# Another order of the feed-forward tail of an attention and feed-forward layer, in half batches

## The diff under test

All of it lies in the tail, but for two things inside the last pair. The orders of all five engines are written out by hand, in steps of half a batch (512 tokens) for the projections, the squares, the gates and the second norm.

- k has a PSUM place of its own (`k_in`), which was the place of the turned sums. `tokens_in` holds the turned tokens and v.
- The sums of batch 2 are turned at the head of the tail into `gate_in` and copied to `y` by ScalarE (two more copies of 128x512). The sums of batch 3 are turned in halves into the two shared banks.
- Each norm of each batch has its own places for its moments, so the wait for the norm before goes away.
- The weights of the mix are worked out by VectorE in the last pair, and no longer in the tail. The moments of batch 1 and the norm of batch 0 stand ahead of the last pair's reciprocals and last two turned tiles on VectorE.
- TensorE has the feed-forward products of batches 0 and 1 ahead of the last pair's first output projection.
- The last norm is split into 6 tiles for ScalarE and 2 for VectorE (was 4 and 4), and the last batch is stored in two halves.

```diff
-        sums_in, tokens_in, gate_in = ps_s
+        k_in, tokens_in, gate_in = ps_s
...
@@ TensorE
-            def turn_sums(b):
+            def turn_sums():
+                pe.wait_ge(s_evac, SLOTS * ALL_PAIRS)
                 for c in range(2):
-                    pe.wait_ge(s_yadd[c], PAIRS * (b + 1))
-                    at_least(pe, f_x1[c], b)
-                for t in range(TILES):
-                    ins = turn(sums_in[:, t * P:(t + 1) * P], y[:, b * N + t * P:b * N + (t + 1) * P], ident[:, :])
-                ins.then_inc(f_yt, 1)
+                    pe.wait_ge(s_yadd[c], PAIRS * 3)
+                    for t in range(4 * c, 4 * c + 4):
+                        ins = turn(gate_in[:, t * P:(t + 1) * P], y[:, 2 * N + t * P:2 * N + (t + 1) * P], ident[:, :])
+                    ins.then_inc(f_sums, 1)
...
+            def project_k(b, c):
                 pe.wait_ge(f_wk, 2)
...
+                pe.wait_ge(f_x1c, 2 * b + c + 1)
+                at_least(pe, f_relu, 2 * (b - 1) + c + 1 if b > 0 else 0)
+                for n in range(2):
+                    ins = mm(k_in[:, c * HALF:(c + 1) * HALF], ffn_k[:, n, :],
+                             x1t[:, 1 - n + c * HALF:1 - n + (c + 1) * HALF], start=(n == 0), stop=(n == 1))
+                ins.then_inc(f_k, 1)
...
-            pe.wait_ge(s_evac, SLOTS * ALL_PAIRS)
+            turn_sums()
             project_out(LAST - 1, 1)
-            turn_normed(0)
+            turn_normed(0, 0)
+            turn_normed(0, 1)
+            project_k(0, 0)
+            project_k(0, 1)
+            turn_normed(1, 0)
+            turn_normed(1, 1)
+            project_r(0, 0)
+            project_v(0, 0)
+            project_k(1, 0)
+            project_r(0, 1)
             project_out(LAST, 0)
-            for b in range(B):
-                project_k(b)
-                if b == 2:
-                    turn_sums(3)
-                project_r(b)
-                if b == 0:
-                    values(LAST, 1, (2,))
-                project_v(b)
-                if b == 1:
-                    project_out(LAST, 1)
-                if b + 1 < B:
-                    turn_normed(b + 1)
-                if b == 0:
-                    turn_sums(2)
-                    values(LAST, 2, (3,))
+            values(LAST, 1, (2,))
+            project_r(1, 0)
+            project_v(0, 1)
+            project_k(1, 1)
+            values(LAST, 2, (3,))
+            turn_normed(2, 0)
+            turn_normed(2, 1)
+            project_r(1, 1)
+            project_out(LAST, 1)
+            turn_half(3, 0)
+            project_v(1, 0)
+            project_v(1, 1)
+            turn_half(3, 1)
+            project_k(2, 0)
+            project_r(2, 0)
+            project_k(2, 1)
+            turn_normed(3, 0)
+            turn_normed(3, 1)
+            project_r(2, 1)
+            project_k(3, 0)
+            project_v(2, 0)
+            project_k(3, 1)
+            project_v(2, 1)
+            project_r(3, 0)
+            project_r(3, 1)
+            project_v(3, 0)
+            project_v(3, 1)
@@ VectorE
+                    if p == LAST and t == 3:
+                        weights_of_mix()
                     if p == LAST and t == 4:
                         first_moments(0)
 
+            first_moments(1)
+            factors(0, 0)
+            first_norm(0)
             recips_of(LAST)
-            first_norm(0)
             turn_tile(LAST, TILES - 1, 0)
+            factors(1, 0)
+            first_norm(1)
             turn_tile(LAST, TILES - 1, 1)
...
+            relu(0, 0)
             mix(0)
...
+            relu(0, 1)
+            relu(1, 0)
+            gated(0, 0)
+            first_moments(2)
+            mix(1)
...
@@ ScalarE
+            take_values(LAST - 1, 2)
+            deviations(0, 0)
+            take_last_sums(0)
+            deviations(1, 0)
+            first_norm(0)
+            take_tokens(0, 0)
+            take_tokens(0, 1)
+            take_previous(0)
             take_out(LAST - 1, 1)
...
+            gate_of(2, 0)
+            gate_of(2, 1)
+            second_norm(1, 0, 0, 4)
+            second_norm(1, 1, 4, 8)
+            gate_of(3, 0)
+            gate_of(3, 1)
+            deviations(2, 1)
+            second_norm(2, 0, 0, 4)
+            second_norm(2, 1, 4, 8)
+            deviations(3, 1, 0)
+            deviations(3, 1, 1)
+            second_norm(3, 0, 0, 4)
+            second_norm(3, 1, 4, 6)
@@ SyncE
+            sp.wait_ge(f_fin[0], B)
+            store(B - 1, 0, 4)
+            sp.wait_ge(f_fin[1], B)
+            sp.wait_ge(f_last, 1)
+            store(B - 1, 4, TILES)
```

More of the change, by code:

```diff
@@ L109 @@
         TURNS += users_of_banks(_p, _t)
+TURNS += [("sum", 3, 0), ("sum", 3, 1)]
 BANK = {_turn: n % NSHARED for n, _turn in enumerate(TURNS)}
 BANK_BEFORE = {_turn: TURNS[n - NSHARED] for n, _turn in enumerate(TURNS) if n >= NSHARED}
-def norms_before(b, half):
-    return (2, 4, 6, 7)[b] if half else (0, 1, 3, 5)[b]
 def at_least(eng, sem, value):
@@ L163, in build @@
         ffn_t = sb("ffn_t", [P, 3, C])
[L164 to L168, removed]
+        moments0 = sb("moments0", [P, 11 * TILES])
         ps_s = [psum(f"ps_s{n}", [P, N]) for n in range(NSCORES)]
@@ L242, in build @@
         f_yt = sem("f_yt")
[L243 to L247, removed]
+        f_stats = [sem(f"f_stats{k}") for k in range(2)]
+        f_mv = [sem(f"f_mv{k}") for k in range(2)]
+        f_dev = [sem(f"f_dev{k}") for k in range(2)]
+        f_rstd = [sem(f"f_rstd{k}") for k in range(2)]
+        f_shift = [sem(f"f_shift{k}") for k in range(2)]
         f_x1 = [sem(f"f_x1{c}") for c in range(2)]
@@ L273, in build, with sums_of, moments_at, parts_of @@
         gate = [tokens(tile[:, n, :]) for n in (2, 3)]
-        def sums_of(b):
-            return normed[b] if b < 2 else tokens(sums_in[:, :])
+        def sums_of(b, t):
+            if b < B - 1:
+                return normed[b][:, t, :]
+            return ps_x[BANK["sum", b, t // 4]][:, t % 4 * P:(t % 4 + 1) * P]
+        def moments_at(b, k, lo, hi):
+            n = 2 * b + k - 1
+            part = tile[:, 4, n * 11 * TILES:(n + 1) * 11 * TILES] if n >= 0 else moments0[:, :]
+            return part[:, lo * TILES:hi * TILES]
+        stats = [[moments_at(b, k, 0, 6).rearrange("p (t s) -> p t s", s=6) for b in range(B)] for k in range(2)]
+        mv = [[moments_at(b, k, 6, 8).rearrange("p (t s) -> p t s", s=2) for b in range(B)] for k in range(2)]
+        dev = [[moments_at(b, k, 8, 9) for b in range(B)] for k in range(2)]
+        rstd = [[moments_at(b, k, 9, 10) for b in range(B)] for k in range(2)]
+        shift = [[moments_at(b, k, 10, 11) for b in range(B)] for k in range(2)]
+        def parts_of(b, k, c):
+            if k == 0 or b < B - 1:
+                return b, slice(0, TILES)
+            return b + c, slice(4 * c, 4 * c + 4)
         mix_r = pt[:, 0:N]
         act_k = pt[:, N:2 * N]
-        sums_in, tokens_in, gate_in = ps_s
+        k_in, tokens_in, gate_in = ps_s
         block = ctx.enter_context(nc.Block())
@@ L340, in _, with store @@
                 move(p, 3)
-            for b in range(B):
[L343 to L347, removed]
+            def store(b, lo, hi):
+                sp.dma_start(out[b, lo * P:hi * P, :].rearrange("(t p) c -> p t c", p=P), normed[b][:, lo:hi, :]
+                             ).then_inc(f_stored, 16)
+            for b in range(B - 1):
+                for c in range(2):
+                    sp.wait_ge(f_fin[c], b + 1)
+                store(b, 0, TILES)
+            sp.wait_ge(f_fin[0], B)
[3 more added lines that the diff above has]
+            store(B - 1, 4, TILES)
+            sp.wait_ge(f_stored, 16 * (B + 1))
         @block.gpsimd
@@ L398, in add_out, with add_gated, square @@
                 pool.tensor_tensor(cols, cols, ot[:, c * HALF:(c + 1) * HALF], ALU.add).then_inc(s_yadd[c], 1)
[L400 to L410, removed]
+            def add_gated(b, c):
+                part = normed[b][:, 4 * c:4 * c + 4, :]
+                pool.wait_ge(f_gate, 2 * b + c + 1)
+                pool.tensor_tensor(part, part, gate[b % 2][:, 4 * c:4 * c + 4, :], ALU.add).then_inc(f_sum, 1)
+            def square(b, c):
+                part = act_k[:, c * HALF:(c + 1) * HALF]
+                pool.wait_ge(f_relu, 2 * b + c + 1)
+                pool.tensor_tensor(part, part, part, ALU.mult).then_inc(f_act, 1)
             for p in range(ALL_PAIRS):
@@ L428, in _ @@
             add_out(LAST - 1, 1)
+            square(0, 0)
             norm(LAST, 0)
-            for b in range(B):
-                square(b)
-                if b == 0:
-                    add_out(LAST, 0)
-                if b == 1:
[L435 to L438, removed]
+            square(0, 1)
+            square(1, 0)
+            add_gated(0, 0)
+            add_out(LAST, 0)
+            add_gated(0, 1)
+            norm(LAST, 1)
+            square(1, 1)
+            add_out(LAST, 1)
```

(208 more changed lines are left out.)

92 lines of the change are left out of this document (15 added, 77 removed).

## What the kernel has to compute

```python
x = L0_attn_x                                   # (4, 1024, 128), f32
x = _layernorm(x + attn(x, Wq, Wkv, Wo, bo))    # 16 heads of 64, causal, exp(s - rowmax)
x = _layernorm(x + ffn(x, W_r, W_k, W_v, mu_r, mu_k))

def ffn(x, W_r, W_k, W_v, mu_r, mu_k):
    x_prev = concatenate([zeros((B, 1, C)), x[:, :-1, :]], axis=1)
    xr = mu_r * x + (1.0 - mu_r) * x_prev
    xk = mu_k * x + (1.0 - mu_k) * x_prev
    r = sigmoid(einsum('btc,dc->btd', xr, W_r))
    k_act = square(relu(einsum('btc,dc->btd', xk, W_k)))
    return r * einsum('btc,dc->btd', k_act, W_v)

def _layernorm(x, eps=1e-5):
    return (x - mean(x)) / sqrt(var(x) + eps)   # over the last axis
```

## The kernel as it stood

| what | value |
|---|---|
| median of 3 runs | 1112.6 us (1112.58 to 1112.87) |
| the profiled execution's own time | 1111.76 us |
| its span in the profile | 1110.0 us |
| granted TensorE clock, mean | 0.986 |
| TensorE matmul, busy | 1037.7 us, 93% |
| VectorE, busy | 914.9 us, 82% |
| ScalarE, busy | 748.0 us, 67% |
| GpSimd, busy | 579.4 us, 52% |

### Profiler output for the unedited kernel

The page is one execution under the profiler, slowest core; times in us unless marked ns, Lnnn a source line. Parts: engine busy times, 40 slices in busy tenths (PEclk is TensorE's granted clock), DMA queues, the critical chain, the costliest instruction groups (busy, mean ns, idle before and its releaser), DMA issues. The chain is left out here.

```text
span 1110.0 us, 22041 instructions
## 1 busy us (share of the span) xinstructions
PE 1037.7 (93%) x7427; PEld 676.6 (61%) x7427; DVE 914.9 (82%) x1546; ACT 748.0 (67%) x1706; POOL 579.4 (52%) x918
## 2 busy tenths in 40 slices
PE   7799999999999999999999999999999999999684
PEld 5565666666656666666666666666666666666363
DVE  5888888988887888888877988888888888889564
ACT  5666666666676676666766666666667666676475
POOL 5355655555556555565564555556655556563233
PEclk9999999999999999999999999999999999999698
DMA  5245565545555645455555454555565445555601
GB/s 159 72 111 124 124 143 135 122 108 123 125 120 130 143 121 122 117 117 131 129 126 137 112 123 112 126 133 125 136 143 125 114 120 117 130 128 128 144 19 57
DMA packets 74193, 134.05 MB, mean 121 GB/s; under 512 B 26849, under 2 KB 36833, under 8 KB 74081
## 3 DMA queue, kind: packets, MB, share of 16 engines
q1 hardware_dynamic: 73504, 132.26, 50.6%
q10 hardware_dynamic: 576, 0.39, 0.1%
HBM read 21.17 MB, written 2.36 MB: 21 GB/s over the span
## 5 line engine op out<-in xcount | busy, mean ns | idle before, releaser
L679 DVE TENSOR_SCALAR_CACHE_REDUCE tile<-ps_s 128x1024 f32<-128x1024 f32 x512 | 608.1, 1222 | 137.9 <-PE ps_s L872 132.7
L535 ACT ACTIVATE tile<-tile,neg_max 128x640 f32<-128x640 f32 (+7 forms) x512 | 396.2, 774 | 211.0 <-POOL tile L383 210.8
L872 PE MATMUL ps_s<-ks,qs 64*128 64x512 f32 x3072 | 425.5, 409 | 10.1 <-DVE tile L679 8.3
L383 POOL TENSOR_SCALAR_AFFINE_SELECT tile<-tile 128x128 f32<-128x128 f32 x512 | 149.5, 293 | 455.6 <-DVE tile L679 453.5
L872 PEld LDWEIGHTS ps_s<-ks,qs 64*128 64x128 f32 x3072 | 269.6, 185 | 129.1 <-issue 61.1
L926 PE MATMUL ps_x<-pt,vs 128*64 128x256 f32 (+1 forms) x2560 | 270.2, 362 | 0.0
L688 DVE STREAM_TRANSPOSE stage<-tile 128x640 f32<-128x640 f32 (+3 forms) x256 | 255.0, 1025 | 0.0
L926 PEld LDWEIGHTS ps_x<-pt,vs 128*64 128x64 f32 x2560 | 173.1, 137 | 108.2 <-issue 34.2
L885 PE MATMUL ps_x<-ident,tile 128*128 128x128 f32 x640 | 117.1, 290 | 26.3 <-ACT pt L583 15.6
L885 PEld LDWEIGHTS ps_x<-ident,tile 128*128 128x128 f32 x640 | 69.0, 140 | 106.7 <-issue 51.7
L806 PE MATMUL ps_x<-xs,ws 128*128 128x512 f32 x381 | 119.0, 421 | 0.6 <-DVE xs L654 0.5
(11 more groups left out here) (83 smaller groups left out, 576.2 us busy)
## 6 DMA issues: line engine op xcount, KB each, us to landing
pt<-stage SPq DMA_DIRECT2D x512, 120.0 KB, 2.4
pt<-stage SPq DMA_DIRECT2D x512, 88.0 KB, 2.1
rb<-recips SPq DMA_DIRECT2D x64, 256.0 KB, 4.1
out<-y SPq DMA_DIRECT2D x4, 512.0 KB, 3.2
y<-in_L_attn_x SPq DMA_DIRECT2D x3, 512.0 KB, 8.3
pt<-in_L_attn_Wkv SPq DMA_DIRECT2D x2, 384.0 KB, 6.6
pt<-in_L_attn_x SPq DMA_DIRECT2D x2, 256.0 KB, 4.5
wos<-in_L_attn_Wo SPq DMA_DIRECT2D x1, 512.0 KB, 7.1
```

The costliest lines, as they stand in the source:

```text
L383: pool.affine_select(out=block_of, in_=block_of, compare_op=ALU.is_ge, fill=fill, base=0, pattern=[[-1, P]], channel_multiplier=1).then_in ...
L535: act.activation(cols, cols, ACT.Exp, bias=neg_max[:, at:at + 1], scale=-1.0, accum_out=sums[:, p % 2, a, t:t + 1]).then_inc(s_exp, 1)
L679: dve.tensor_scalar(tile[:, at, :], ps_s[scores_at(p, t, a)][:, :], -SCALE, None, ALU.mult, ALU.min, accum_out=neg_max[:, at:at + 1]).then ...
L872: ins = mm(ps_s[scores_at(p, t, a)][:, c * HALF:(c + 1) * HALF], qs[rows, p % 2, qh, t * P:(t + 1) * P], ks[rows, p % 2, kh, c * HALF:(c + ...
```

## Measured

New time over old: 0.9834, so faster.

| kernel | median, us | ratio to before, 95% interval |
|---|---|---|
| before | 1112.59 (1112.15 to 1112.87, 4 runs) | |
| changed | 1093.96 (1093.79 to 1094.41, 4 runs) | 0.9834 (0.9817 to 0.9851) |

The change takes 18.6 us off. The profiled execution took 1094.0 us, its span is 1092.0 us (1110.0 before), so the profiles differ by 18.0 us.

A forecast was written before the change was run, and what follows sets the result against it. The prediction took the tail, the last 80 us of 1110.0 us, as bound by the order, with no engine full. Its terms, 8 + 7 + 1 + 1.5 - 2 = 15.5 us of gain, gave 1097 us, range 1089 to 1105 us.

The forecast's parts named there:

- the last batch in halves: End of the tail: storing and norming the last batch in halves was to gain 1.5 us.
- costs: Tail: later reciprocals and last turned tiles, two more ScalarE copies and new waits of in-order engines were to lose 2 us.
- The head: Start of the tail: 9.4 us of batches 0 and 1 work moved ahead of TensorE's 6.5 us wait, 8 us gained.
- The overlap: Later tail: batches overlap since k has its own place, saving half of VectorE's 14.3 us of waits, 7 us.
- The table loads: Tail, ScalarE: two fewer table switches, 2.6 us, of which 1 us on the path.
- The strongest case against: Tail: engines hold each other at the last pair's late DMA, overlap lost, 1116 us; slower by over 0.2% given 0.03.

## Looking back

### Why the prediction was right, and where two steps of it failed

The prediction was 1097 us, from 15.5 us of gain; 1093.96 us was measured, 18.6 us of gain. Two of its terms failed, 1.5 us for the last batch in halves and 2 us of costs, and it has no term for the clock, which made 4.1 us of the gain.

**The main cause** is the order in which TensorE, and the engines that feed it, take the work of the tail. Not the places: with all the new places and splits, but with the work batch after batch as before, the kernel took 1112.69 us, ratio 1.0004 (0.9995 to 1.0013) to the kernel before. With the better order TensorE stood idle for 13.9 us less, and it was granted a higher clock (0.993 after 0.986), which made the same matmuls 4.1 us shorter; together these are the 18.0 us between the two profiles. No run changed the clock without the order, so how much the order would bring at an equal clock is not shown.

**The head** was to bring 8 us: feed-forward products moved ahead of an output projection that waits 6.5 us for the last pair's reciprocals. That was right in its mechanism. The work was misread a little: it was counted at 9.4 us with the whole of batch 0's v, of which half still stands behind that projection, so it was 8.4. With k, r and v of batch 0 moved ahead of it alone, the kernel before took 1104.26 us instead of 1112.07, 7.8 us less; with that part alone undone in the changed kernel it took 1104.73 us instead of 1093.96, 10.8 us more. In the traces of the two kernels the stretch from 1030 us to the end of the last pair's values is 4.6 us shorter with 4.7 us more of work in it, together 9.3 us, so the term was sized a little low. Of these, 6.9 us are less idle time of TensorE, and about 1.8 us are the clock, granted at 0.88 instead of 0.74 (an estimate from the traces: 4.7 us of work came in and four turned tiles, some 0.5 us, now lie ahead of 1030 us, and yet TensorE is busy for only 2.35 us more).

**The overlap** was to bring 7 us, taken as half of VectorE's 14.3 us of waits for v and the gates. Between the end of the last pair's values and the end of the last v the traces show 6.7 us, the moved work taken off. The size is right, but no reason was given for the half, so that it fits is luck, and the reading was loose: what counts there is TensorE's idle time. It fell from 35.07 - 28.17 = 6.9 to 23.65 - 21.46 = 2.2 us, and about 2.0 us more came from the clock, granted at 1.00 instead of 0.95 of full speed (28.17 - 21.46 us less busy, of which 4.7 us is work moved to the head). The chain of waits of the kernel before shows where the largest of these idle times came from:

```profile
1078.41 3.19 ACT y L515 x8
1081.60 0.30 ACT dev L483
...
1082.33 1.27 DVE y L723 x4
1083.60 0.61 DVE pt L779
...
1084.28 1.05 POOL pt L410
...
1085.37 3.18 PE ps_s L989 x16
```

Batch 2's k was done by 1078.4 us. Its relu (L779) stood on VectorE behind the first norm of batch 3 (L723), and that norm's factors on ScalarE (L483) behind eight tiles of another batch's second norm (L515). So v (L989) began at 1085.37 us, after 4.3 us of idle TensorE, and ran mostly at the half clock (granted 1.00 in its first 0.4 us, and 0.50 from 1086.2 us on): 16 matmuls took 3.18 us, where 2.15 us is what batch 3's took. In the changed kernel batch 3's turned tokens and k fill that gap. With batches 2 and 3 alone put back one after the other it took 1097.07 us, 3.1 us more. That is one of the overlaps; the others were not undone one by one.

**The table loads** were to bring 1 us of 2.6. There are two fewer in the tail, seven against nine, at 1.283 us each. Their part was not measured apart from the order.

**The last batch in halves** was to bring 1.5 us by the split norm and store. This step failed. With the split and the store put back the kernel took 1093.80 us (1092.72 to 1095.42) beside 1093.96, and from the end of the last v to the span's end its trace has 10.3 us, where the changed kernel has 10.1: 0.2 us. The end is nevertheless about 1.9 us shorter than the 12.0 us of before, and the two timelines show where. Before, from the last v on:

```profile
1095.81 2.15 PE L989 MATMUL ps_s<-ffn_t,pt 128*128 128x128 f32 x16 [0.17 <-POOL pt L410]
1097.27 1.28 ACT L525 ACT_TABLE_LOAD   x1
...
1098.57 1.09 ACT L525 ACTIVATE tile<-ps_s 128x512 f32<-128x512 f32 x2
1099.20 1.28 DVE L785 TENSOR_TENSOR tile<-tile,ps_s 128x512 f32<-128x512 f32 x2 [3.97 <-ACT tile L525]
...
1103.27 0.62 DVE L708 BATCH_NORM_AGGREGATE mv<-stats 128x2 f32<-128x6 f32 x8
```

After:

```profile
1079.27 1.06 ACT L566 ACTIVATE tile<-ps_s 128x512 f32<-128x512 f32 x2
...
1080.73 1.16 PE L1110 MATMUL ps_s<-ffn_t,pt 128*128 128x128 f32 x8 [1.44 <-POOL pt L432]
...
1082.72 0.67 DVE L820 TENSOR_TENSOR tile<-tile,ps_s 128x512 f32<-128x512 f32 x1
...
1085.57 0.36 DVE L773 BATCH_NORM_AGGREGATE tile<-tile 128x2 f32<-128x6 f32 x4
```

Before, v was done at 1097.96 us, but the gates came from ScalarE only after that, since they stood behind another second norm and a table load; VectorE waited 3.97 us for them and had both halves still to multiply. After, the gates are ready at 1080.33 us, ahead of the last v (1081.89), and one half of the gate product is already done. From the end of v to the last moments it was 1103.89 - 1097.96 = 5.9 us and is 1085.93 - 1081.89 = 4.0 us. From there to the span's end it is 6.1 us in both. So most of it was again the order, ahead of the split. Not all: with the new places and halves but the old order, this end took 11.2 us, 0.8 us less than before. The order of the end was not undone by itself.

**The costs** were put at 2 us, for the later reciprocals and new waits. This step failed too: the reciprocals' broadcast was 3.0 us later, and it cost nothing that the runs show. With the reciprocals put back ahead of the norm the kernel took 1094.05 us (1093.68 to 1094.41) beside 1093.96 (1093.79 to 1094.41). The projection that waits for them now has other work ahead of it, so the same change that made them late had also taken them off the path. In the profiled execution k ran mostly at the half clock there; in another, of a kernel with the same head, it ran at the full clock, and the projection then waited 1.99 us for the norm, so the cover is thin. Had the head stayed as before, the delay would have shown: with the old head and the late reciprocals the first k started 1.6 us later than in the kernel before. The new waits and ScalarE's two more copies were not measured apart in the new order; with the new places in the old order the last v ended 1.7 us later than before, so they are not shown to be free everywhere.

The strongest case against, 1116 us, was that every engine would be held at the last pair's late DMA. It did not come: in the changed kernel TensorE did not wait ahead of the last pair's last values (1054.89 us), and the clock of that stage rose.

The stages of the profiles add up to 18.0 us, 2.5 us more than the forecast's sum of 15.5. The head is 1.3 us more and the end 0.5 us more, the overlap is 0.3 us less, the 1 us for the table loads lies somewhere in these stages and is not seen apart, and the 2 us of costs do not show. The medians differ by 18.6 us, 0.6 us more than the profiles.

### What to carry to other kernels

On an in-order engine, look at what stands behind each long wait: work that is ready and independent there is the gain, and it can be sized by its own durations at the full clock. If TensorE is granted a low clock around such a wait, price that too: here it was 4.1 us of 18.0. A place of its own for a buffer can be worth nothing until the order uses it, as here, so judge the order and the places as one change. Before charging a delay to a change, ask whether its consumer still waits for it in the new order.

### What the runs showed of the hardware that was not expected

The head's instructions are the same in the changed kernel and in the one with only the last norm and store undone, but the half clock fell on other stretches. A window of the changed kernel and batch 0's k in its timeline, and then the same of that one, with the norm's projection; columns as above:

```profile
1035.00:1040.00 5.00, 5.00 (x12) 2.64 (x11) 3.25 (x8) 4.16 (x8) 1.26 (x1) 0.50 0.42 93
...
1036.23 5.63 PE L1086 MATMUL ps_s<-x1t,full 128*128 128x512 f32 x8
```

```profile
1035.00:1040.00 5.00, 4.87 (x19) 2.52 (x18) 4.97 (x10) 4.76 (x10) 1.73 (x2) 1.00 0.47 107
...
1035.96 3.67 PE L1083 MATMUL ps_s<-x1t,full 128*128 128x512 f32 x8
...
1047.33 1.12 PE L1046 MATMUL ps_x<-ot,wos 128*128 128x512 f32 x2 [1.99 <-POOL ot L413]
```

Ahead of both, TensorE had the same idle time of 2.2 us and then 0.6 to 0.7 us. In the first, batch 0's k took 5.63 us, in the second 3.67 us. But in the second TensorE then waited 1.99 us for GpSimd's norm, and the last pair's second group of values, behind that projection, took 4.28 us, where it took 2.60 us in the changed kernel. The clock's two levels are 1.2 and 2.4 GHz (granted 0.50 and 1.00 in the two windows), and which stretch got the lower one changed from execution to execution, while the span changed by 1.6 us. The Trainium skill, in "TensorE: Matmul & The Clock Gate", under "What's actually happening", says that the number of matmuls at the lower clock at a kernel's start varies from run to run. These traces show the like in the middle of one, with 5.63 against 3.67 us for the same eight matmuls.

A switch of ScalarE's function table costs here what its record says and no more. The chain of waits of the changed kernel:

```profile
1080.33 0.02 issue
1080.35 1.28 ACT L516
1081.63 0.01 issue
1081.64 0.31 ACT tile L516
```

The activation before the load ends at 1080.33 us and the one behind it begins at 1081.64, 1.31 us later. The Trainium skill, in "ScalarE: Activation LUTs", under "What ACT_TABLE_LOAD costs", has about 1283 ns for the load and a drain of about 1380 ns with it. The load agrees with the 1283 ns of every load here. No drain shows between the two activations, and the measurement decides: the nine loads of the old tail cost ScalarE some 1.3 us each.
